# Attention in which ScalarE sums the exponentials of the first 1024 keys, and the maximum product leads each step

## Chip, cores and metric

The kernel runs on one core of a Trainium2 chip. The metric is device time in microseconds for one launch; the kernel before takes 4751.12 us (median).

## What is computed

A transformer layer over 4096 tokens of width 512 in fp32: attention with 16 heads of width 32 that share one key and one value head, then a mixture of 16 experts and a shared expert. The change touches the attention alone:

```python
q = q * cos + _rotate_half(q) * sin          # 16 heads
k = k * cos + _rotate_half(k) * sin          # one head for all
scores = jnp.matmul(q, jnp.swapaxes(k, -1, -2)) * hd ** (-0.5)
attn = jax.nn.softmax(scores, axis=-1)       # over 4096 keys
out = jnp.matmul(attn, v)
x = x + ga * (out.reshape(B, T, E) @ w_out)
```

## The kernel before

Phases run one after another: projection, attention, routing, shared expert, experts. `attention_phase` works in 128 **units**: 8 blocks of 512 queries times 16 heads (`unit(b, s, ...)`, s the head; four heads make a turn, v = s % 4). A unit has 16 **steps** j, each with two key tiles of 128 keys, so 32 tiles for the 4096 keys.

Every score is computed twice. `max_product` (L649) puts queries on the partitions: 128 queries by 512 keys into one of the four banks of `ps_max`. There are 32 in a unit: four query tiles of eight products, numbered 0 to 7 here. VectorE reduces each one to a maximum (`reduce_chunk`, L740) and TensorE takes a bank again once its reduction is done (L701). They run 7 steps ahead (`LEAD`): step j works on query tile (j+7)//4 of the unit that follows. After the last one, `split_maxima` (L747 to L750) makes the negative maxima, which SyncE copies into two extra rows of `q_ext`. `score` (L656) puts keys on the partitions: 128 keys by 512 queries, the maximum already subtracted, into a ring of three banks `ps_s`. ScalarE takes the exponential into `probs` (L635), and a score waits for the exponential of three scores before.

`weigh_group` (L664) multiplies the exponentials of eight key tiles by the values, at the steps j with j % 4 == 1 (`VISIT`); four products with 32 columns each run side by side. The sum over keys, the softmax's denominator, has two parts: GpSimd adds the `probs` of steps 0 to 10 pair by pair (L587, ten additions a unit), and `add_weights` (L677), at step 5 of the next unit, sums that result (two halves) and the ten remaining key tiles on TensorE, twelve halves in all, with a stationary operand of ones, into a bank of the `ps_s` ring. ScalarE copies the weighed values out at step 2 of the next unit (`copy_acc`, L604) and the sums at key tile 12 (`copy_sums`, L612). SyncE moves both into place; for each turn VectorE merges them (`merge_acc`, L758), inverts the sums and multiplies (`scale`, L770). In four heads of a block, TensorE also projects a tile of the block before (L683). Each engine runs its own stream in the order in which it is written, so an instruction that waits holds back all behind it.

Of the kernel before, what the change touches and what calls it, by code (L numbers as in the profile page):

```python
# [14 lines left out]
P = 128  # L15
# [35 lines left out]
SUM_VISIT = 5  # L51
SUM_AT = 2 * (SUM_VISIT + 1)
O_STEP = 3
POOL_PAIRS = 11
# [3 lines left out]
MERGES = {(0, 5): (0, 1), (0, 9): (2,), (1, 5): (3,)}  # L58
# [367 lines left out]
def attention_phase(nc, sem, kept, x, w_out, x2, q_parts, inv_rows, k_ext, v_ext, xg, out):  # L426


    with ExitStack() as ctx:
# [5 lines left out]
        chunk_max = [sb(f"chunk_max{n}", [P, TPB, CHUNKS]) for n in range(2)]  # L435
        neg_pair = sb("neg_pair", [P, TPB, 2])
# [5 lines left out]
        acc_parts = sb("acc_parts", [P, 4, BLK])  # L442
        sum_parts = sb("sum_parts", [P, 4, BLK // HD])
# [22 lines left out]
        inv_stored, inv_spread = sem("inv_stored"), sem("inv_spread")  # L466
        o_done, x2_ready, vstep = sem("o_done"), sem("x2_ready"), sem("vstep2")
# [22 lines left out]
        def tail_sum_event():  # L490
            return UNITS * EVENTS - 1

# [18 lines left out]
        def _(sp):  # L511
# [25 lines left out]
            def finish(u, v, n, copied_sums):  # L537

                sp.wait_ge(acc_copied, u + 1)
                move(acc_copy[n], acc_parts, v, HD, acc_moved[n])  # L540
                sp.wait_ge(exp_done, copied_sums)
                move(sum_copy[n], sum_parts, v, 1, sum_moved[n])

            def unit(b, s, first, last):
                u, v, n = b * H + s, s % HPI, s % 2
                if not first:
                    before = (s - 1) % HPI
                    if not (last and s + HPI - 1 >= H):
                        sp.wait_ge(s_done, event(u - 1, KT - 1, isinstance(u, int) and u == 1) + 1)
                        load_queries(u + HPI - 1, before)  # L550
                    finish(u - 1, before, 1 - n, sum_event(u - 1) + 1)
                if not (last and s == H - 1):
                    place_maxima(u + 1, (v + 1) % HPI, 1 - n)
                if v == 0 and not (isinstance(u, int) and u == 0):
                    spread_inverses(b * TURNS + s // HPI)
# [10 lines left out]
            place_maxima(0, 0, 0)  # L566
            sp.dma_start(x_in[:, :, :], x_tiles[:, 0:TPB, :]).then_inc(xin_loaded, 16)
# [3 lines left out]
            finish(UNITS - 1, HPI - 1, (UNITS - 1) % 2, tail_sum_event() + 1)  # L571
# [7 lines left out]
        def _(pool):  # L579
            def unit(b, s, first, last):  # L580
                u, n = b * H + s, s % 2
                for i in range(1, POOL_PAIRS):
                    pool.wait_ge(exp_done, event(u, 2 * i + 1, first) + 1)
                    if i >= 2:
                        pool.wait_ge(pool_step, u * (POOL_PAIRS - 1) + i - 1)
                    before = probs[0] if i == 1 else pool_sum[n]
                    pool.tensor_tensor(pool_sum[n][:, :], before[:, :], probs[i][:, :], ALU.add).then_inc(pool_step, 1)  # L587
# [5 lines left out]
            by_blocks(pool, unit)  # L593

        @block.scalar
        def _(act):
            def copy_acc(u, n, group):

                if group is not None:
                    act.wait_ge(acc_merged, 2 * group)  # L600
# [5 lines left out]
            def copy_sums(u, n, at, place, group):  # L606
                if group is not None:
                    act.wait_ge(sum_merged, group)
# [10 lines left out]

            def unit(b, s, first, last):  # L620
                u, n = b * H + s, s % 2
                halves[1 - n] = b * (H // 2) + (s - 1 - (1 - n)) // 2
                group = b * TURNS + s // HPI if s % HPI == 1 and not (isinstance(b, int) and b == 0 and s == 1) else None
                for j in range(PAIRS):
                    if j % GP == 0 and not first:
                        act.wait_ge(group_weighed, (u - 1) * GROUPS + j // GP + 1)
                        act.wait_ge(pool_step, (u - 1) * (POOL_PAIRS - 1) + min(j + GP, POOL_PAIRS) - 1)
                    if j == VISIT + 1 and not first:
                        copy_acc(u - 1, 1 - n, group)
                    for m in range(2):  # L630
                        kt = 2 * j + m
                        if kt == SUM_AT and not first:
# [3 lines left out]
                                       ACT.Exp, scale=SCALE).then_inc(exp_done, 1)  # L636

            act.wait_ge(blank_zero, 1)
            act.activation(exp_warm[:, :], blank[:, 0, 0:1], ACT.Exp)
            by_blocks(act, unit)  # L640
# [4 lines left out]
        def _(pe):  # L645
            def max_product(n, i):
# [3 lines left out]
                          k_ext[0:QROWS, part * BLK:(part + 1) * BLK], start=True, stop=True).then_inc(m_done, 1)  # L650

# [17 lines left out]
            def add_weights(u, n, at, place):  # L669

                pe.wait_ge(exp_done, at - RING + 1)
                pe.wait_ge(pool_step, (u + 1) * (POOL_PAIRS - 1))
                halves = [probs[kt // 2][:, (kt % 2) * BLK:(kt % 2 + 1) * BLK] for kt in range(2 * POOL_PAIRS, KT)]
# [47 lines left out]
            for i in range(KT + 2 * LEAD):  # L721
                if i % KT == 0:
                    pe.wait_ge(q_loaded[i // KT], 48)
                if i >= 4:
                    pe.wait_ge(max_done, i - 3)
# [10 lines left out]
        def _(ve):  # L736
            chain = Chain(ve, vstep)

            def reduce_chunk(n, i):
                ve.tensor_reduce(chunk_max[n][:, i // CHUNKS, i % CHUNKS:i % CHUNKS + 1], ps_max[:, i % 4, :], AX.X, ALU.max).then_inc(max_done, 1)  # L740

            def split_maxima(u, n, placed):

                ve.wait_ge(max_done, (u + 1) * KT)
# [3 lines left out]
                ve.tensor_reduce(neg_pair[:, :, 0], chunk_max[n][:, :, :], AX.X, ALU.max, negate=True)  # L748
                chain.step(ve.tensor_reduce(neg_pair[:, :, 1].bitcast(F32R), chunk_max[n][:, :, :], AX.X, ALU.max))
                ve.tensor_reduce(max_parts[n][:, 1, :].bitcast(F32), neg_pair[:, :, :], AX.X, ALU.add).then_inc(parts_ready, 1)  # L750

            def merge_acc(group, half):

                at = slice(half * BLK // 2, (half + 1) * BLK // 2)
# [730 lines left out]
```

## Time and profile before

| | us |
|---|---|
| median of 3 runs | 4751.12 |
| lowest, highest | 4749.62, 9082.75 |
| profiled execution | 4746.4 |
| its span (first to last instruction) | 4744.7 |
| TensorE busy in it | 4521.3 |
| GpSimd, VectorE, ScalarE busy | 3345.3, 3173.3, 2399.2 |

The profile is of one execution. Busy time counts instructions in the engine; matrix products overlap one another, so the spacing of their starts says more than their length. PEld is the loading of a product's stationary operand, which runs beside the product before it.

### The profile page before, as it was taken

The numbers are of one execution on the slowest core, as the hardware profiler recorded it, in microseconds if no ns is written. First come the engines' busy times: TensorE is split into PE (matmuls) and PEld (weight loads), VectorE is DVE, ScalarE is ACT, GpSimd is POOL, SyncE is SP. The second block draws the span as 40 slices with busy tenths as digits, with TensorE's granted clock in tenths as the row PEclk, the third lists the DMA queues.
The fourth block names the chain that finished last, engine by engine and source line by source line (L and its number), as shares of the span: only waits on it lengthen the run. The fifth ranks groups of instructions, "written<-read, shape, count | busy, mean of one in ns | idle before, by whom it ended". The sixth has DMA issues, their size and how long they took to land. (4 is left out here: it accounts for less than half of the span.)

```text
span 4744.7 us, 79438 instructions
## 1 busy us (share of the span) xinstructions
PE 4521.3 (95%) x23064; PEld 2709.0 (57%) x23064; DVE 3173.3 (67%) x5606; ACT 2399.2 (51%) x4818; POOL 3345.3 (71%) x1734
## 2 busy tenths in 40 slices
PE   6879999999999999999999999999999858999898
PEld 4546666665666666656666666566666423333476
DVE  4468887788788878877887888788778453222122
ACT  1326666666666656656666666566666540000111
POOL 1339998898889889988988898899889706600011
PEclk9979999999999999999999999999999979999999
DMA  4221111100010001001000100010010033111464
GB/s 156 79 80 41 44 42 28 37 22 22 20 41 22 21 21 40 22 22 37 21 22 20 41 22 22 19 40 23 20 37 23 15 104 108 36 35 35 164 191 100
DMA packets 194158, 224.85 MB, mean 47 GB/s; under 512 B 100221, under 2 KB 100221, under 8 KB 193216
## 3 DMA queue, kind: packets, MB, share of 16 engines
q1 hardware_dynamic: 177296, 195.10, 13.8%
q0 software_dynamic: 14848, 17.12, 1.6%
q10 hardware_dynamic: 1584, 7.47, 0.4%
q8 instruction: 200, 3.28, 0.3%
q14 instruction: 230, 1.88, 0.1%
HBM read 124.31 MB, written 86.07 MB: 44 GB/s over the span
## 5 line engine op out<-in xcount | busy, mean ns | idle before, releaser
L587 POOL TENSOR_TENSOR pool_sum<-pool_sum,probs 128x1024 f32<-128x1024 f32 x1152 | 2755.8, 2392 | 245.3 <-ACT probs L635 152.9
L740 DVE TENSOR_REDUCE chunk_max<-ps_max 128x1 f32<-128x512 f32 x4096 | 2508.2, 681 | 577.4 <-PE ps_max L649 576.3
L635 ACT ACTIVATE probs<-ps_s 128x512 f32<-128x512 f32 x4096 | 2066.4, 624 | 603.8 <-PE ps_s L656 603.5
L656 PE MATMUL ps_s<-q_ext,k_ext 98*128 98x512 f32 x4096 | 1706.8, 417 | 17.3 <-issue 15.9
L649 PE MATMUL ps_max<-k_ext,q_ext 96*128 96x512 f32 x4096 | 1649.1, 405 | 14.4 <-DVE chunk_max L740 9.5
L649 PEld LDWEIGHTS ps_max<-k_ext,q_ext 96*128 96x128 f32 x4096 | 1267.5, 309 | 169.5 <-DVE chunk_max L740 27.8
L656 PEld LDWEIGHTS ps_s<-q_ext,k_ext 98*128 98x128 f32 x4096 | 777.4, 190 | 472.9 <-issue 450.7
L664 PE MATMUL ps_acc<-probs,v_ext 128*32 128x512 f32 x8192 | 990.7, 601 | 1.0 <-ACT probs L635 1.0
L664 PEld LDWEIGHTS ps_acc<-probs,v_ext 128*32 128x32 f32 x8192 | 214.5, 109 | 441.3 <-issue 440.0
L587 POOL TENSOR_TENSOR pool_sum<-probs 128x1024 f32<-128x1024 f32 x128 | 304.2, 2377 | 177.6 <-ACT probs L635 177.3
L677 PE MATMUL ps_s<-probs,v_ext 128*32 128x512 f32 x2560 | 351.3, 592 | 0.7 <-POOL pool_sum L587 0.7
L612 ACT ACTIVATE sum_copy<-ps_s 128x512 f32<-128x512 f32 x128 | 76.5, 597 | 497.7 <-PE ps_s L677 470.3
L1192 ACT ACTIVATE sig<-ps_g 128x512 f32<-128x512 f32 (+1 forms) x48 | 28.6, 596 | 433.2 <-PE ps_g L1208 433.2
L677 PEld LDWEIGHTS ps_s<-probs,v_ext 128*32 128x32 f32 x2560 | 96.5, 110 | 230.7 <-issue 230.4
L1315 POOL MEMSET nothing<- 128x2 int32 x1 | 0.1, 100 | 320.0 <-POOLq L1100 320.0
L1218 PE MATMUL ps_d<-sw_dn,mid 128*128 128x512 f32 (+1 forms) x384 | 184.6, 628 | 17.7 <-DVE mid L1242 17.7
L1208 PE MATMUL ps_g<-h_all,sw_in 128*128 x384 | 175.5, 600 | 18.1 <-PEq L854 18.1
L203 POOL TENSOR_TENSOR early<-by_cos,by_sin 128x256 f32<-128x256 f32 x64 | 46.8, 731 | 202.1 <-DVE by_sin L381 202.1
L293 PE MATMUL ps_qkv<-w_attn_sb,h_t 128*128 128x64 f32 (+1 forms) x512 | 152.7, 442 | 24.9 <-ACT h_t L223 24.9
L604 ACT ACTIVATE acc_copy<-ps_acc 128x512 f32<-128x512 f32 x128 | 76.5, 598 | 191.3 <-PE ps_acc L664 181.3
L758 DVE TENSOR_REDUCE weighed<-acc_parts 128x256 f32<-128x1024 f32 x64 | 127.1, 2026 | 41.3 <-DMA acc_parts<-acc_copy 41.3
L1313 POOL TENSOR_TENSOR add_to<-slot_rows,nothing 128x2 int32<-128x2 int32 x16 | 3.0, 187 | 211.3 <-DVE e_out L1416 207.3
(173 smaller groups left out, 2516.8 us busy)
## 6 DMA issues: line engine op xcount, KB each, us to landing
acc_parts<-acc_copy SPq DMA_DIRECT2D x512, 64.0 KB, 2.0
q_ext<-q_part SPq DMA_DIRECT2D x384, 64.0 KB, 1.9
q_part<-early SPq DMA_DIRECT2D x16, 1024.0 KB, 5.6
wg<-in_L_ffn_w_gate_dram SPq DMA_DIRECT2D x16, 704.0 KB, 5.3
wu<-in_L_ffn_w_up_dram SPq DMA_DIRECT2D x16, 704.0 KB, 7.7
x_row<-x SPq DMA_DIRECT2D x34, 256.0 KB, 2.6
xg<-blank SPq DMA_DIRECT2D x16, 529.0 KB, 3.2
slot_rows<-xg SPq DMA_DIRECT2D x16, 529.0 KB, 3.9
```

Of the source, the lines that this page charges most:

```text
L293: last = pe.matmul(ps_qkv[n][:, lo:hi], h_t[n][:, k, :], w_sb[:, k, lo:hi], start=(k == 0), stop=(k == KC - 1))
L587: pool.tensor_tensor(pool_sum[n][:, :], before[:, :], probs[i][:, :], ALU.add).then_inc(pool_step, 1)
L604: act.activation(acc_copy[n][:, :], ps_acc[:, :], ACT.Copy).then_inc(acc_copied, 1)
L635: act.activation(probs[j][:, m * BLK:(m + 1) * BLK], ps_s[:, place_of(kt, first), :], ACT.Exp, scale=SCALE).then_inc(exp_done, 1)
L649: pe.matmul(ps_max[:, i % 4, :], q_ext[n][0:QROWS, :].rearrange("r (p j) -> r p j", j=TPB)[:, :, j], k_ext[0:QROWS, part * BLK:(part + 1) ...
L656: pe.matmul(ps_s[:, place_of(kt, first), :], k_ext[:, kt * P:(kt + 1) * P], q_ext[v][:, :], start=True, stop=True).then_inc(s_done, 1)
L664: last = pe.matmul(ps_acc[HD * c:HD * (c + 1), :], v_ext[:, kt, 0:HD], probs[kt // 2][:, (kt % 2) * BLK:(kt % 2 + 1) * BLK], start=(g == 0 ...
L677: last = pe.matmul(ps_s[HD * c:HD * (c + 1), place, :], v_ext[:, 0, HD:2 * HD], moving, start=(i < 4), stop=(i >= len(halves) - 4))
L740: ve.tensor_reduce(chunk_max[n][:, i // CHUNKS, i % CHUNKS:i % CHUNKS + 1], ps_max[:, i % 4, :], AX.X, ALU.max).then_inc(max_done, 1)
L758: ve.tensor_reduce(weighed[:, at], acc_parts[:, :, at].rearrange("p c n -> p n c"), AX.X, ALU.add).then_inc(acc_merged, 1)
L1208: last = pe.matmul(bank[:, :], w_in[:, k, at:at + P], h_all[:, k, bass.ds(b * BLK, BLK)], start=(k == 0), stop=(k == KC - 1))
L1218: last = pe.matmul(ps_d[j % 2][:, :], mid[0:M, f, j * P:(j + 1) * P], w_dn[0:M, f, :], start=(f == 0), stop=(f == FT))
```

## The change

ScalarE sums the exponentials of the first 1024 keys from `ps_max` itself. Products 0 and 1 of a query tile stay in banks 0 and 1; VectorE reduces both in one instruction of 1024 columns (28 reductions a unit for 32); ScalarE makes a bias from that maximum, takes the exponential of the 1024 columns with an accumulated sum per query (`sum_first`, the elements go to `unused`), and only then are the two banks free (`free_bank`). Four such pairs run in each unit, behind the exponentials of the steps with j % 4 == 1. One more small exponential a unit (`find_factor`) brings the sum from that maximum to the row's final one; GpSimd multiplies it in (`scale_first`).

GpSimd's ten additions now take steps 4 to 14, and `add_weights` is left with four halves and goes to step 9 (`copy_sums` to key tile 20). In each step the maximum product now comes ahead of the score. `split_maxima` has two more small reductions; the merge is in four parts instead of two; the `scale` of a turn moves from VectorE to GpSimd; `acc_parts` and `sum_parts` are doubled; SyncE moves two more small tiles a unit and orders its copies anew. The expert phase, whose weights and rows already are in four buffers, is not in the diff.

```diff
-POOL_PAIRS = 11
+POOL_FIRST = 4
+POOL_LAST = 14
-SUM_VISIT = 5
+SUM_VISIT = 9
-MERGES = {(0, 5): (0, 1), (0, 9): (2,), (1, 5): (3,)}
+MERGES = {(0, 5): (0,), (0, 9): (1,), (0, 13): (2,), (1, 1): (4,), (1, 5): (3,)}
 # ScalarE
+            def sum_first(u, n, t, moved):
+                act.wait_ge(max_done, u * REDUCES + t * (CHUNKS - 1) + 1)
+                act.activation(first_bias[t % 2][:, :], chunk_max[n][:, t, 0:1], ACT.Copy, scale=-SCALE).then_inc(bias_ready, 1)
+                if moved is not None:
+                    act.wait_ge(first_moved[n], 32 * moved)
+                act.wait_ge(bias_ready, u * TPB + t + 1)
+                act.activation(unused[:, :], ps_max[:, 0:2, :].rearrange("p a n -> p (a n)"), ACT.Exp, bias=first_bias[t % 2][:, :],
+                               scale=SCALE, accum_out=first_sum[n][:, t:t + 1]).then_inc(first_summed, 1)
...
+                    if j == PAIRS - LEAD + 1 and not (last and s == H - 1):
+                        find_factor(u + 1, 1 - n)
...
+                    if j % GP == VISIT and not (last and s + ahead >= H):
...
+                        sum_first(u + ahead, m, jj // GP, moved)
 # TensorE
+            def free_bank(u, i):
+                if 0 <= (i - 4) % CHUNKS < 2:
+                    pe.wait_ge(first_summed, u * TPB + (i - 4) // CHUNKS + 1)
+                else:
+                    pe.wait_ge(max_done, u * REDUCES + reduced(i - 4))
...
-                halves = [probs[kt // 2][:, (kt % 2) * BLK:(kt % 2 + 1) * BLK] for kt in range(2 * POOL_PAIRS, KT)]
+                halves = [probs[kt // 2][:, (kt % 2) * BLK:(kt % 2 + 1) * BLK] for kt in range(2 * POOL_LAST + 2, KT)]
...
-                    score(u, v, 2 * j, first)
...
-                        if m:
-                            score(u, v, 2 * j + 1, first)
                         if maxima:
...
-                            pe.wait_ge(max_done, (u + 1) * KT + 2 * (j + LEAD) + m - 3)
+                            free_bank(u + ahead, 2 * jj + m)
                             max_product((v + ahead) % HPI, 2 * jj + m)
+                        score(u, v, 2 * j + m, first)
 # VectorE
+                if part < 2:
+                    ve.tensor_reduce(chunk_max[n][:, t, 0:1], ps_max[:, 0:2, :].rearrange("p a n -> p (a n)"), AX.X, ALU.max).then_inc(max_done, 1)
 # GpSimd
+                    if i == POOL_SCALES and v == 1 and not (early and turn == 0):
+                        scale(b * TURNS + turn - 1, (turn - 1) % TURNS, b * TPB if turn == 1 and not early else None)
```

## Rows read from the trace of the kernel before

**Rows 1.** The page's busy time, share of the span and count.

```profile
PE 4521.3 (95%) x23064; PEld 2709.0 (57%) x23064; DVE 3173.3 (67%) x5606; ACT 2399.2 (51%) x4818; POOL 3345.3 (71%) x1734
```

**Rows 2.** Groups by line and form: busy us, mean ns, idle before.

```profile
L656 PE MATMUL ps_s<-q_ext,k_ext 98*128 98x512 f32 x4096 | 1706.8, 417 | 17.3 <-issue 15.9 <-ACT probs L635 1.2
L649 PE MATMUL ps_max<-k_ext,q_ext 96*128 96x512 f32 x4096 | 1649.1, 405 | 14.4 <-DVE chunk_max L740 9.5 <-DMA q_ext<-q_part 4.9
```

**Rows 3.** Timeline of one unit, TensorE: start us, length us, engine and line.

```profile
2002.23 0.50 PE L656 MATMUL ps_s<-q_ext,k_ext 98*128 98x512 f32 x1
...
2002.57 0.40 PE L649 MATMUL ps_max<-k_ext,q_ext 96*128 96x512 f32 x1
...
2005.88 0.40 PE L649 MATMUL ps_max<-k_ext,q_ext 96*128 96x512 f32 x1
...
2008.06 0.50 PE L656 MATMUL ps_s<-q_ext,k_ext 98*128 98x512 f32 x1
...
2017.55 0.40 PE L649 MATMUL ps_max<-k_ext,q_ext 96*128 96x512 f32 x1
...
2022.32 0.50 PE L656 MATMUL ps_s<-q_ext,k_ext 98*128 98x512 f32 x1
...
2028.13 0.50 PE L656 MATMUL ps_s<-q_ext,k_ext 98*128 98x512 f32 x1
```

**Rows 4.** The same unit on the other engines.

```profile
1999.58 1.28 DVE L740 TENSOR_REDUCE chunk_max<-ps_max 128x1 f32<-128x512 f32 x2
1999.73 12.26 POOL L587 TENSOR_TENSOR pool_sum<-pool_sum,probs 128x1024 f32<-128x1024 f32 x5
...
2001.40 1.29 DVE L740 TENSOR_REDUCE chunk_max<-ps_max 128x1 f32<-128x512 f32 x2
...
2002.77 4.03 ACT L635 ACTIVATE probs<-ps_s 128x512 f32<-128x512 f32 x8 [1.71 <-PE ps_s L656]
...
2003.01 4.88 DVE L740 TENSOR_REDUCE chunk_max<-ps_max 128x1 f32<-128x512 f32 x8 [0.32 <-PE ps_max L649]
...
2015.85 14.68 POOL L587 TENSOR_TENSOR pool_sum<-pool_sum,probs 128x1024 f32<-128x1024 f32 x6 [0.77 <-ACT probs L635]
...
2017.07 0.40 PE L649 MATMUL ps_max<-k_ext,q_ext 96*128 96x512 f32 x1
2017.21 0.19 PEld L656 LDWEIGHTS ps_s<-q_ext,k_ext 98*128 98x128 f32 x1
2017.31 0.41 PE L656 MATMUL ps_s<-q_ext,k_ext 98*128 98x512 f32 x1
```

**Rows 5.** A late maximum product in another unit's timeline.

```profile
2057.97 1.27 DVE L740 TENSOR_REDUCE chunk_max<-ps_max 128x1 f32<-128x512 f32 x2
...
2058.69 0.31 PEld L649 LDWEIGHTS ps_max<-k_ext,q_ext 96*128 96x128 f32 x1 [0.17 <-DVE chunk_max L740]
```

**Rows 6.** Groups by line and form, from all phases: nearest prices.

```profile
L758 DVE TENSOR_REDUCE weighed<-acc_parts 128x256 f32<-128x1024 f32 x64 | 127.1, 2026 | 41.3 <-DMA acc_parts<-acc_copy 41.3
...
L770 DVE TENSOR_TENSOR att_t<-weighed,inv_sum 128x512 f32<-128x512 f32 x31 | 48.1, 1550 | 0.0
...
L203 POOL TENSOR_TENSOR early<-by_cos,by_sin 128x256 f32<-128x256 f32 x64 | 46.8, 731 | 202.1 <-DVE by_sin L381 202.1
...
L1336 ACT ACTIVATE slot_cols<-ps_x,mod_cols 128x256 f32<-128x256 f32 x64 | 30.9, 562 | 47.2 <-PE ps_x L1360 47.2
...
L1192 ACT ACTIVATE sig<-ps_g 128x512 f32<-128x512 f32 x40 | 23.9, 597 | 383.0 <-PE ps_g L1208 383.0
...
L775 DVE TENSOR_TENSOR x_out<-ps_acc,x_in 128x512 f32<-128x512 f32 x28 | 19.4, 692 | 66.5 <-PE ps_acc L683 66.5
...
L1406 DVE TENSOR_TENSOR esig<-ps_gu,esig 128x256 f32<-128x256 f32 x32 | 13.6, 424 | 101.5 <-ACT esig L1346 101.5
L1346 ACT ACTIVATE esig<-ps_gu 128x256 f32<-128x256 f32 x32 | 12.3, 384 | 165.3 <-PE ps_gu L1372 165.3
```

**Rows 7.** One line's instructions: durations in ns, least, median, most.

```profile
L639 ACT ACTIVATE exp_warm<-blank x1: 203/203/203, 288.1 to 288.1; 128x1 f32<-128x1 f32 x1
```

More of the change, by code:

```diff
@@ L550, in unit @@
                         load_queries(u + HPI - 1, before)
-                    finish(u - 1, before, 1 - n, sum_event(u - 1) + 1)
+                    turn_before = (s - 1) // HPI % 2
+                    move_acc(u - 1, before, 1 - n, turn_before)
+                if v == 1 and not (isinstance(u, int) and u == 1):
+                    spread_inverses(b * TURNS + s // HPI)
                 if not (last and s == H - 1):
                     place_maxima(u + 1, (v + 1) % HPI, 1 - n)
-                if v == 0 and not (isinstance(u, int) and u == 0):
-                    spread_inverses(b * TURNS + s // HPI)
+                    move_first(u + 1, (v + 1) % HPI, 1 - n, (s + 1) // HPI % 2)
+                if not first:
+                    move_sums(before, 1 - n, turn_before, sum_event(u - 1) + 1)
                 if isinstance(b, int) and b == 0:
@@ L636, in unit @@
                                        ACT.Exp, scale=SCALE).then_inc(exp_done, 1)
+                    ahead, jj = (1, j + LEAD) if j < PAIRS - LEAD else (2, j + LEAD - PAIRS)
+                    if j % GP == VISIT and not (last and s + ahead >= H):
+                        w, m = s + ahead, (n + ahead) % 2
+                        moved = None
+                        if jj == 0 and not (isinstance(b, int) and b == 0 and w < 2):
+                            moved = b * (H // 2) + (w - m) // 2
+                        sum_first(u + ahead, m, jj // GP, moved)
             act.wait_ge(blank_zero, 1)
             act.activation(exp_warm[:, :], blank[:, 0, 0:1], ACT.Exp)
+            for t in range(TPB):
+                sum_first(0, 0, t, None)
+            find_factor(0, 0)
+            for t in range(LEAD // GP + 1):
+                sum_first(1, 1, t, None)
             by_blocks(act, unit)
@@ L747, in split_maxima @@
                 ve.tensor_reduce(max_parts[n][:, 0, :], chunk_max[n][:, :, :], AX.X, ALU.max, negate=True)
[L748 to L754, printed above, removed]
-                if half == 0:
+                ve.tensor_reduce(neg_parts[:, :, 0], chunk_max[n][:, :, :], AX.X, ALU.max, negate=True)
@@ new lines, in split_maxima, with merge_acc @@
+                ve.tensor_reduce(neg_parts[:, :, 2], chunk_max[n][:, :, 0:1], AX.X, ALU.max)
+                chain.step(ve.tensor_reduce(neg_parts[:, :, 1].bitcast(F32R), chunk_max[n][:, :, :], AX.X, ALU.max))
+                ve.tensor_reduce(max_parts[n][:, 1, :].bitcast(F32), neg_parts[:, :, 0:2], AX.X, ALU.add).then_inc(parts_ready, 1)
+                ve.tensor_reduce(below[n][:, :], neg_parts[:, :, 0::2], AX.X, ALU.add).then_inc(below_ready, 1)
+            def merge_acc(group, g, i):
+                at = slice(i * P, (i + 1) * P)
+                if i == 0:
@@ L756, in merge_acc @@
                     for n in range(2):
                         ve.wait_ge(acc_moved[n], 128 * (group + 1))
-                ve.tensor_reduce(weighed[:, at], acc_parts[:, :, at].rearrange("p c n -> p n c"), AX.X, ALU.add).then_inc(acc_merged, 1)
-            def invert(group):
+                    if not (isinstance(group, int) and group == 0):
+                        ve.wait_ge(att_ready, group)
+                ve.tensor_reduce(weighed[:, at], acc_parts[g][:, :, at].rearrange("p c n -> p n c"), AX.X, ALU.add).then_inc(acc_merged, 1)
@@ L835, in _ @@
             group = NB * TURNS - 1
-            merge_acc(group, 0)
-            merge_acc(group, 1)
-            invert(group)
-            ve.wait_ge(acc_merged, 2 * (group + 1))
+            for i in range(TPB):
+                merge_acc(group, (TURNS - 1) % 2, i)
+            invert(group, (TURNS - 1) % 2)
+            ve.wait_ge(acc_merged, TPB * (group + 1))
             ve.wait_ge(inv_spread, 16 * HPI * (group + 1))
```

119 lines of the change are left out of this document (81 added, 38 removed).

## Prediction

> **What bounds the kernel now.** I read the busy shares first, then the groups by line, then the timeline of one unit. TensorE is busy 95% of the span [rows 1], and its two large groups, 4096 scores and 4096 maximum products, stand idle for 17.3 and 14.4 us in all [rows 2]. It waits for nobody, so the time is what it is given to do. The timeline gives the prices by the starts [rows 3]. Sixteen products run from 2002.23 to the sixteenth at 2005.88: the second comes 0.34 behind the first, the others 0.235 apart. From that last product over a weigh group to the next product are 2.18 us (to 2008.06). A cycle of four steps is 5.83 us. Where `add_weights` follows the weigh group, 2017.55 to 2022.32 are 4.77 us, so `add_weights` costs 4.77 - 2.18 = 2.59. Four cycles and that make 25.91, and the unit from 2002.23 to 2028.13 takes 25.90.
>
> The helpers are near, though. GpSimd takes 12.26 us for five additions, 2.45 each, and had 0.77 us idle ahead of one run [rows 4]: ten are 24.5 of 25.9. ScalarE's eight exponentials take 4.03 and VectorE's eight reductions 4.88 [rows 4]; with 0.6 and 0.67 for the last one, these are 0.49 and 0.60 apiece in a row, where TensorE gives one each 0.47 and pauses in the weigh group only.
>
> **The gain.** `add_weights` falls from twelve halves to four: 2.59 x 4/12 = 0.86, a saving of 1.73 us a unit. A unit would be 24.18 and, over 128 units, 221 us would go. TensorE's products are otherwise the same in number; their order alone costs nothing, as both kinds run at 0.235.
>
> **What is added, on ScalarE and in a chain.** I count from the first product behind a weigh group (t = 0). In the new order the products stand at: m2 0, s2 0.34, m3 0.58, s3 0.81, m4 1.05, s4 1.28, m5 1.52, s5 1.75, m6 1.99, s6 2.22, m7 2.46, s7 2.69, then m0 2.93, s0 3.16, m1 3.40, s1 3.63, and m2 again at 5.83. Others can read a product 0.44 after its start (2002.57 to 2003.01, 0.54 for the first: 2002.23 to 2002.77) [rows 3, 4]. A product's stationary operand is wanted when the product before it starts.
>
> m4 needs bank 0, which now goes through a chain: m1 done, a 1024-column reduction, the bias, the long exponential. Its prices:
> - Reduction of 1024: two of 512 take 1.28 from start to end [rows 4]; one instruction saves the second's fixed part, 0.60 less 512 columns at (0.692 - 0.424)/256 [rows 6], so 1.21, and VectorE is free after 1.14.
> - Handover from engine to engine: a reduction from 2057.97 to 2058.64, the load that waits at 2058.69: 0.05 [rows 5].
> - Bias, 128x1: 0.20, the smallest exponential [rows 7].
> - Exponential of 1024 columns: 256 take 0.384 and 512 take 0.597, so 1024 take 1.02; two operands per partition raise 256 to 0.562, so one adds 0.09: 1.11 [rows 6].
> - Reading the accumulated sum: no row has one. From below nothing, from above a small instruction of its own, 0.20 [rows 7]. I take 0.10, between them.
>
> From the reduction's end until TensorE sees the bank free: 0.05 + 0.20 + 0.05 + 1.11 + 0.10 + 0.05 = **1.56** (1.46 to 1.66). ScalarE can start its next exponential 1.41 after that end, as those in a row overlap by 0.11. The Trainium skill (ScalarE: Activation LUTs, What ACT_TABLE_LOAD costs) gives an exponential with a bias per partition 280 ns + 0.833 ns per column: an estimate of 1.13 by that page, which would add some 5 us in all; no row shows one of 1024 columns.
>
> **Where it lands on the path.** VectorE, undisturbed, reduces m2 from 0.54, m7 to 4.14, and then the pair from 4.14 (m1 was readable at 3.84) to 5.35, which is -0.48 of the next cycle. The bank is free at -0.48 + 1.56 = 1.08; m4's operand is wanted at 0.81. A late maximum product delays all by as much. A late score has 0.12 free: in rows 4 the operand came 0.14 behind the product before, and the score still 0.24 behind it. If a cycle was stretched by over 0.30, the pair starts as soon as m1 is readable and ends at -0.78: free at 0.78, just in time.
>
> On ScalarE the two copies now stand behind a long exponential, and the exponential of s2 behind the copy. s5 may not start before that one is done.
> - Steps 2 to 5: ScalarE free at -0.48 + 1.41 = 0.93, `copy_acc` 0.49, exponential of s2 from 1.42 to 2.02, s5's operand at 2.07 against 1.52 + 0.12. Late by 0.43, and 0.02 for each of four more scores, as ScalarE takes 0.49 to TensorE's 0.47: **0.51**.
> - Steps 6 to 9: stretched before, so m4 and s5 are in time: 0. But `split_maxima` stands ahead of the next pair. It takes 0.54 now (2000.86 to 2001.40 [rows 4]), with two more small ones about 0.8. The pair ends at 6.15, and the cycle, with `add_weights`, is 6.69: -0.54.
> - Steps 10 to 13: ScalarE free at 0.87, `find_factor` 0.20 and `copy_sums` 0.49, s2's exponential from 1.56 to 2.16, s5's operand at 2.21 against 1.64, and 0.08: **0.65**.
> - Steps 14 to 1: stretched before: 0.
>
> 1.16 of the 1.73 us go back. The unit is 24.18 + 1.16 = 25.34, 0.56 under before; over 128 units, 72 us. The first 46 products run through the same chain with nothing beside them; each eight take 1.56 + 1.21 + four reductions, some 0.7 of handing over, 5.9, for eight reductions' 4.8: six times 1.1, 7 us to pay, once. That makes 4746.4 - 72 + 7 = 4681 against the profiled execution; the median lies 5 above it: **4686 us**.
>
> **Edits that I cost at nothing, and their cover.** The merge's parts are of half the columns, 1.0 us each by L758 [rows 6], and stand behind the pair's reduction, while the weigh group runs. Uncovered they would cost 4 us a turn, 1 a unit. The 28 reductions are no slower than the 32. GpSimd: `scale` is 128x512, between 0.73 for 256 and 2.45 for 1024 columns, 1.3 a turn [rows 4, 6], with `scale_first` under 0.4 a unit: 24.9 against 25.34. Its ten additions start at about 9.5 us of a unit, behind the exponential of step 5, and end at 34; `add_weights` waits for them at about 41, so a lag of 7 us is covered, and behind it wait all of TensorE's products. SyncE's `move_first` waits for step 10, with only `move_sums` behind it; `spread_inverses` now stands ahead of `place_maxima`, at step 1 against step 8, and TensorE waits for the maxima at the next unit's start only. Were it later than that, the whole unit would wait.
>
> **Rivals.**
> - *The gain is kept.* If sum and bias are quicker than I took them, or ScalarE's copies overlap better, no stall remains: 24.18 a unit, 4751 - 221 + 7 = **4537**. For it speaks that ScalarE has 1.7 us idle in the weigh pause [rows 4]; against it, that each pair's wait for VectorE stands in just that pause.
> - *GpSimd is the bound.* The Trainium skill (GPSIMD Engine Reference, Engine selection) says to keep elementwise work on two inputs off GpSimd, where it is about 2x slower; the move of `scale` goes against it. By rows, GpSimd's 24.9 a unit would then set the pace once the stalls are gone: 25.9 - 24.9 = 1.0, 128 us, **4630**. Against it: in four of sixteen heads the projection gives it time to catch up. On VectorE `scale` takes 1.55 [rows 6], so GpSimd is the cheaper place here.
> - *Slower: the long exponential sets each cycle.* If the chain is not 1.56 but over 1.59, the other two cycles stall as well. At 1.86 these two lose 0.27 each (-0.78 + 1.86 - 0.81), and those with a copy, by the same steps, 0.54 and 0.68: 1.76, and the gain is gone. From there each 0.1 costs 0.4 a unit; at 2.1, 2.7 a unit are lost, 1.0 more than saved: 4751 + 128 + 7 = **4886**. For it speaks that the accumulated sum has no row; against it, that all other parts of the chain have near ones.
>
> **Chances.** Within 2% is about what a measurement of this kernel can tell from no change, 4656 to 4846. Partial give-back, 4630 to 4755: 0.60, of which 0.12 below 4656. Gain kept or GpSimd's bound, below 4656: 0.23. Longer chain within 2%: 0.07; over it: 0.10. So faster 0.35, same 0.55, slower 0.10. The range 4580 to 4800 leaves out the better half of the kept gain and most of the slow case.
>
> **What would show it.** L677's count falls to a third. Units of 25.3 us, with operand loads of L656 waiting for L635 and L612 just behind steps 2 and 10, about 0.5 and 0.65 us each, and hardly one of L649 waiting for ScalarE. If every cycle shows L649 waiting for the long exponential, the chain is longer than I took it. If `add_weights` waits for L587's successor, GpSimd is the bound. If units are 24.2, the give-back was wrong.

## The result, and the profile after

The changed kernel takes **4685.34 us** (median; 4681.74 to 4689.61), beside 4751.66 for the kernel before on the same chip: a ratio of 0.9865, 95% interval 0.9849 to 0.988. That is 1.35% faster: clear of no change by its interval, within the 2% called "same", and 0.7 us from the number predicted. One execution of the kernel before, of 9082.75 us, was in a slow state; it counts in the median 4751.66 but not in the ratio, which is of fast executions alone. Two terms of the sum were off, in opposite directions; below, each is measured by itself.

The line of the page that answers to [rows 1], and the groups that answer to [rows 2, 6] (columns as there):

```profile
PE 4434.4 (95%) x21016; PEld 2631.9 (56%) x21016; DVE 3127.5 (67%) x5383; ACT 3101.2 (66%) x6482; POOL 3378.4 (72%) x1797
```

```profile
L635 POOL TENSOR_TENSOR pool_sum<-pool_sum,probs 128x1024 f32<-128x1024 f32 x1152 | 2746.5, 2384 | 153.0 <-ACT probs L704 53.7 <-POOL pool_sum L635 1.0
...
L829 DVE TENSOR_REDUCE chunk_max<-ps_max 128x1 f32<-128x1024 f32 x512 | 623.7, 1218 | 6.5 <-PE ps_max L730 5.4
L679 ACT ACTIVATE unused<-ps_max,first_bias 128x1024 f32<-128x1024 f32 x512 | 570.9, 1115 | 19.2 <-ACT first_bias L675 1.0
...
L853 DVE TENSOR_REDUCE weighed<-acc_parts 128x128 f32<-128x512 f32 x128 | 137.3, 1074 | 43.6 <-issue 40.7 <-DMA acc_parts<-acc_copy 3.0
...
L675 ACT ACTIVATE first_bias<-chunk_max 128x1 f32<-128x1 f32 x512 | 104.0, 203 | 325.6 <-DVE chunk_max L829 301.3
...
L679 ACT ACTIVATION_READ_ACCUMULATOR unused<-ps_max,first_bias 128x1 f32 x512 | 98.4, 192 | 0.0
...
L622 POOL TENSOR_TENSOR att_t<-weighed,inv_sum 128x512 f32<-128x512 f32 x31 | 39.6, 1279 | 0.0
```

TensorE has 2048 products fewer; ScalarE is 702 us busier, and now as busy as VectorE. The prices worked out ahead were near: the pair's reduction 1.218 us (1.21 said), the long exponential 1.115 (1.11), the merge's part 1.07 (1.0), `scale` on GpSimd 1.28 (1.3).

I measure a **unit** by the first scores of two units in a row, as the median over blocks 1 to 6 and heads 1 and 6 to 14, in which nothing is projected: 25.88 us before, **25.25** after; predicted were 25.90 and 25.34. The sum over the trace, first to last score: 326.5 to 3766.7 before, 335.5 to 3697.2 after, which is 78.5 us less. From the first product to the first score it is 36.9 before and 45.4 after, 8.5 more. What follows the last score takes 978.0 and 982.8, 4.8 more. -78.5 + 8.5 + 4.8 = -65.2; the spans, 4744.7 and 4680.0, differ by 64.7, as the first product comes 0.5 later.

A cycle with `copy_acc` (steps 2 to 5) in an undisturbed unit, timeline of TensorE and ScalarE:

```profile
1436.59 1.12 ACT L679 ACTIVATE unused<-ps_max,first_bias 128x1024 f32<-128x1024 f32 x1
...
1436.80 0.63 PE L730 MATMUL ps_max<-k_ext,q_ext 96*128 96x512 f32 x1
1437.00 0.21 PEld L745 LDWEIGHTS ps_s<-q_ext,k_ext 98*128 98x128 f32 x1
1437.26 0.41 PE L745 MATMUL ps_s<-q_ext,k_ext 98*128 98x512 f32 x1
...
1437.50 0.39 PE L730 MATMUL ps_max<-k_ext,q_ext 96*128 96x512 f32 x1
...
1437.61 0.20 ACT L679 ACTIVATION_READ_ACCUMULATOR unused<-ps_max,first_bias 128x1 f32 x1
1437.70 0.59 ACT L655 ACTIVATE acc_copy<-ps_acc 128x512 f32<-128x512 f32 x1
1437.73 0.39 PE L745 MATMUL ps_s<-q_ext,k_ext 98*128 98x512 f32 x1
1437.85 0.31 PEld L730 LDWEIGHTS ps_max<-k_ext,q_ext 96*128 96x128 f32 x1 [0.16 <-ACT unused L679]
1437.97 0.51 PE L730 MATMUL ps_max<-k_ext,q_ext 96*128 96x512 f32 x1
...
1438.18 1.57 ACT L704 ACTIVATE probs<-ps_s 128x512 f32<-128x512 f32 x3
1438.31 0.40 PE L745 MATMUL ps_s<-q_ext,k_ext 98*128 98x512 f32 x1
...
1438.55 0.40 PE L730 MATMUL ps_max<-k_ext,q_ext 96*128 96x512 f32 x1
1438.83 0.19 PEld L745 LDWEIGHTS ps_s<-q_ext,k_ext 98*128 98x128 f32 x1 [0.20 <-ACT probs L704]
```

Three things are to be seen. The second product stands 0.46 behind the first (1436.80, 1437.26), where [rows 3] had 0.34. m4's operand waits 0.16 us for the long exponential, and the product behind m4 stands 0.34 off (1437.97, 1438.31) instead of 0.235. s5's operand waits 0.20 us for the first exponential behind the copy; it loads 2.03 us after m2's start, and 2.07 was worked out.

The cycle with `find_factor` and `copy_sums` (steps 10 to 13):

```profile
2000.94 0.20 ACT L684 ACTIVATE factor<-below 128x4 f32<-128x4 f32 x1
2001.04 0.59 ACT L663 ACTIVATE sum_copy<-ps_s 128x512 f32<-128x512 f32 x1
...
2001.68 0.19 PEld L745 LDWEIGHTS ps_s<-q_ext,k_ext 98*128 98x128 f32 x1 [0.28 <-ACT sum_copy L663]
```

Here s4 waits, for the copy itself, because the sums lie in a bank of its ring. And the factor takes the copy's start back by 0.10, not by 0.20. The Trainium skill (ScalarE: Activation LUTs, What ACT_TABLE_LOAD costs) says that activations in a row overlap by some 93 ns; these rows agree.

The table of waits has these (us in all, times, longest):

```profile
PEld ps_max L730 <- ACT unused L679: 52.6, 157, 11.9
...
PEld ps_s L745 <- ACT probs L704: 36.4, 151, 0.8
PEld ps_s L745 <- ACT sum_copy L663: 33.4, 125, 0.5
```

Each comes about once in a unit (there are 128): 122 of the first and 122 of the second stand in steps 2 to 5, all of the third in steps 10 to 13. So two of the four cycles stall, not all four. The longest, 11.9 us, is in the first products, ahead of the first score. One sign of the prediction did not hold, "hardly one of L649 waiting for ScalarE": m4 waits so once a unit. The prediction's own steps had that bank free at 1.08 and wanted at 0.81, and only the later s5 was priced.

The end of the phase, after and (second fence) before:

```profile
3697.19 0.49 PE L745 MATMUL ps_s<-q_ext,k_ext 98*128 98x512 f32 x1 [0.22 <-ACT probs L704]
...
3710.70 0.22 POOL L615 TENSOR_TENSOR sum_parts<-first_parts 128x16 f32<-128x16 f32 x1
...
3710.89 1.07 PE L766 MATMUL ps_s<-probs,v_ext 128*32 128x512 f32 x2 [10.31 <-POOL pool_sum L635]
...
3717.11 0.29 DVE L860 TENSOR_REDUCE sums<-sum_parts 128x16 f32<-128x80 f32 x1 [8.09 <-DMA sum_parts<-sum_copy]
```

```profile
3766.66 0.51 PE L656 MATMUL ps_s<-q_ext,k_ext 98*128 98x512 f32 x1 [0.23 <-ACT probs L635]
...
3770.79 2.34 PE L677 MATMUL ps_s<-probs,v_ext 128*32 128x512 f32 x18 [0.74 <-POOL pool_sum L587]
...
3778.32 0.25 DVE L764 TENSOR_REDUCE sums<-sum_parts 128x16 f32<-128x64 f32 x1
```

GpSimd adds up to step 14 now. In the last unit, with no unit behind it, `add_weights` waits 10.31 us for the additions, where it waited 0.74, and the sums are added up 19.9 us behind the last score instead of 11.7. Of these 8.3 us (3717.11 - 3697.19 against 3778.32 - 3766.66) 4.8 are left at the end of the span, because what follows the sums ran 3.5 shorter in this execution. That part I take for chance: from the last `x_out` of the attention to the end are 944.5 us before and 940.8 after, and over all thirteen kernels here, whose code there is the same, it is 940.8 to 941.2 in four and 943.9 to 945.1 in nine, with versions of the changed kernel in both groups.

### The profile page after: what moved, and what is told of

It is laid out like the page before. It is cut to its first block and busy times, and to the rows that moved or that the text cites. A ratio compares the mean times of both kernels' runs of the same rounds, so it can differ in the third digit from the quotient of the medians.

```text
span 4680.0 us, 76686 instructions
## 1 busy us (share of the span) xinstructions
PE 4434.4 (95%) x21016; PEld 2631.9 (56%) x21016; DVE 3127.5 (67%) x5383; ACT 3101.2 (66%) x6482; POOL 3378.4 (72%) x1797
## 5 line engine op out<-in xcount | busy, mean ns | idle before, releaser
L831 DVE TENSOR_REDUCE chunk_max<-ps_max 128x1 f32<-128x512 f32 x3072 | 1889.3, 683 | 530.1 <-PE ps_max L730 530.0
L730 PE MATMUL ps_max<-k_ext,q_ext 96*128 96x512 f32 x4096 | 1788.4, 439 | 43.9 <-ACT unused L679 22.0
L745 PE MATMUL ps_s<-q_ext,k_ext 98*128 98x512 f32 x4096 | 1681.2, 411 | 1.2 <-ACT probs L704 1.0
L745 PEld LDWEIGHTS ps_s<-q_ext,k_ext 98*128 98x128 f32 x4096 | 789.7, 193 | 144.0 <-ACT probs L704 36.4
L829 DVE TENSOR_REDUCE chunk_max<-ps_max 128x1 f32<-128x1024 f32 x512 | 623.7, 1218 | 6.5 <-PE ps_max L730 5.4
L679 ACT ACTIVATE unused<-ps_max,first_bias 128x1024 f32<-128x1024 f32 x512 | 570.9, 1115 | 19.2 <-ACT first_bias L675 1.0
L675 ACT ACTIVATE first_bias<-chunk_max 128x1 f32<-128x1 f32 x512 | 104.0, 203 | 325.6 <-DVE chunk_max L829 301.3
L298 PE MATMUL ps_qkv<-w_attn_sb,h_t 128*128 128x64 f32 (+1 forms) x512 | 152.9, 443 | 24.9 <-ACT h_t L228 24.9
L853 DVE TENSOR_REDUCE weighed<-acc_parts 128x128 f32<-128x512 f32 x128 | 137.3, 1074 | 43.6 <-issue 40.7
L1438 ACT ACTIVATE esig<-ps_gu 128x256 f32<-128x256 f32 (+1 forms) x48 | 18.4, 383 | 214.3 <-PE ps_gu L1464 214.3
```

The costliest lines, as they stand in the source:

```text
L298: last = pe.matmul(ps_qkv[n][:, lo:hi], h_t[n][:, k, :], w_sb[:, k, lo:hi], start=(k == 0), stop=(k == KC - 1))
L679: act.activation(unused[:, :], ps_max[:, 0:2, :].rearrange("p a n -> p (a n)"), ACT.Exp, bias=first_bias[t % 2][:, :], scale=SCALE, accum_ ...
L730: pe.matmul(ps_max[:, i % 4, :], q_ext[n][0:QROWS, :].rearrange("r (p j) -> r p j", j=TPB)[:, :, j], k_ext[0:QROWS, part * BLK:(part + 1) ...
L745: pe.matmul(ps_s[:, place_of(kt, first), :], k_ext[:, kt * P:(kt + 1) * P], q_ext[v][:, :], start=True, stop=True).then_inc(s_done, 1)
L829: ve.tensor_reduce(chunk_max[n][:, t, 0:1], ps_max[:, 0:2, :].rearrange("p a n -> p (a n)"), AX.X, ALU.max).then_inc(max_done, 1)
L831: ve.tensor_reduce(chunk_max[n][:, t, part - 1:part], ps_max[:, i % 4, :], AX.X, ALU.max).then_inc(max_done, 1)
```

## The experiments

All ratios are to the kernel before, run on the same chip. The unit is the spacing above. Both kernels with four halves, the short exponential and the short copies leave out a part of the sums, as their expectations say: they measure a term and are no alternatives.

| kernel | us | ratio, 95% | unit, us |
|---|---|---|---|
| before | 4751.66 | 1 | 25.88 |
| after | 4685.34 | 0.9865 (0.9849 to 0.988) | 25.25 |
| before, four halves | 4610.86 | 0.9711 (0.969 to 0.9732) | 24.18 |
| the same, merges apart | 4586.61 | 0.9651 (0.9637 to 0.9666) | 24.18 |
| before, maximum first | 4802.48 | 1.0114 (1.0096 to 1.0132) | 26.31 |
| after, short exponential | 4605.08 | 0.9699 (0.9678 to 0.972) | 24.58 |
| after, short copies | 4634.41 | 0.9759 (0.974 to 0.9779) | 24.85 |
| after, longer chain | 4733.38 | 0.9968 (0.9953 to 0.9983) | 25.61 |
| after, score first | 4772.07 | 1.0049 (1.0031 to 1.0067) | 25.95 |
| after, both products lead | 4691.30 | 0.9876 (0.986 to 0.9893) | 25.28 |
| after, sums ahead | 4657.07 | 0.9805 (0.9788 to 0.9821) | 24.96 |
| and bias on VectorE | **4649.33** | 0.9785 (0.977 to 0.98) | 24.92 |
| and score first behind three weigh groups | 4665.52 | 0.982 (0.9806 to 0.9833) | 25.08 |

A unit by its four cycles, from the first product behind a weigh group to the next such product, in us (medians, the same blocks, heads 1 and 6 to 13). The copies stand in the first and the third, `add_weights` at the end of the second:

| kernel | steps 2 to 5 | 6 to 9 | 10 to 13 | 14 to 1 |
|---|---|---|---|---|
| predicted for after | 6.34 | 6.69 | 6.48 | 5.83 |
| after | 6.26 | 6.80 | 6.24 | 5.95 |
| after, short exponential | 5.93 | 6.79 | 5.94 | 5.93 |
| after, short copies | 5.95 | 6.90 | 5.95 | 6.05 |
| after, longer chain | 6.44 | 6.81 | 6.41 | 5.95 |
| after, score first | 6.60 | 6.83 | 6.57 | 5.97 |

**The gain by itself.** The kernel before, with `add_weights` cut to four halves:

```diff
-                                       ACT.Exp, scale=SCALE).then_inc(exp_done, 1)
+                                       ACT.Exp, scale=SCALE / 64).then_inc(exp_done, 1)
...
-                halves = [probs[kt // 2][:, (kt % 2) * BLK:(kt % 2 + 1) * BLK] for kt in range(2 * POOL_PAIRS, KT)]
+                halves = [probs[kt // 2][:, (kt % 2) * BLK:(kt % 2 + 1) * BLK] for kt in range(KT - 2, KT)]
```

> The kernel before with add_weights cut to four halves (two key tiles and GpSimd's two) and nothing else: it leaves eight key tiles out of the softmax's sum, and the exponentials' scale is divided by 64 so that no sum becomes zero. It measures the gain alone. Prediction and both theories: 1.73 us a unit go, units of 24.17, about 4746 - 221 = 4525 us. Rival, GpSimd sets the pace at ten additions of 2.45: units of 24.5 or more, 4570 us.

The unit fell by 25.88 - 24.18 = 1.70 us, to the very length of the sum; yet the time missed 4525 by 86 us. The first unit of each turn, heads 0, 4, 8 and 12, did not come down with the others: over the phase these hold 75 of the 86 us. In heads 8 and 12 the gap between scores 17 and 18 is 1.97 us in most blocks instead of 0.47, and in each of the 31 turns with a merge the maximum product there waits for VectorE's reduction (1.14 us in the mean). Two merges of 2.03 us stand in a row at step 5, and the long `add_weights` there had hidden them. A second kernel puts them apart:

```diff
-MERGES = {(0, 5): (0, 1), (0, 9): (2,), (1, 5): (3,)}
+MERGES = {(0, 5): (0,), (0, 9): (1,), (0, 13): (2,), (1, 5): (3,)}
```

> The kernel before with add_weights left with four of its twelve halves, as in the run of four halves (4610.9 us), so eight key tiles are left out of the denominator, with the same smaller scale of the exponential (1/64), and the two parts of VectorE's merge at step 5 are now spread over steps 5 and 9, the third at step 13. Theory: what held that run back from 4525 us were the two merges of 2.03 us in a row in the first unit of a turn, which the shortened unit no longer covers; apart, the weigh pauses cover most of each, and the time is about 4570 us or less. Rival: GpSimd's ten additions were what held it: 4610 us again.

It came 24 us lower, not 41: the time of 4570 was missed, and the rival's 4610 too. The stretch is gone at step 5, but in heads 8 and 12 the gap between scores 25 and 26 is now 1.54 us, so behind the plain weigh group of step 9 one whole merge is not hidden either. The first units of the turns still hold 48 us. So it is the merges in the main, and not GpSimd, whose additions are the same in both. GpSimd is near, though: in the last unit `add_weights` waits 6.2 us for it in either kernel, and in block 0, where nothing is projected, 0.2 to 0.8 us in some units. In the changed kernel the parts are half as long (L853, 1.07 us), and the first units of its turns in which nothing is projected, heads 8 and 12, are 25.23: the cover that the prediction named holds there. The second units (heads 1, 9 and 13) are 25.34 to 25.58, by one gap in steps 10 to 13, which no run takes apart.

**The order by itself.** The kernel before with each maximum product ahead of its score:

```diff
-                    score(u, v, 2 * j, first)
...
-                        if m:
-                            score(u, v, 2 * j + 1, first)
...
+                        score(u, v, 2 * j + m, first)
```

> The kernel before with the maximum product ahead of the score in each step and nothing else. As predicted (the order costs nothing): 4751 us. Theory of the order's price (behind each weigh group the first product's operand load is the longer one, 0.31 instead of 0.19, with nothing beside it; the second product then starts 0.46 instead of 0.34 behind the first): four times 0.12 a unit, 58 us, about 4809 us.

The order costs 26.31 - 25.88 = 0.43 us a unit, 55 us in all, where the prediction had nothing. Behind a weigh group (L649 is the maximum product there):

```profile
2030.12 0.31 PEld L649 LDWEIGHTS ps_max<-k_ext,q_ext 96*128 96x128 f32 x1 [0.84 <-DVE chunk_max L738]
2030.13 0.62 PE L649 MATMUL ps_max<-k_ext,q_ext 96*128 96x512 f32 x1
2030.34 0.21 PEld L656 LDWEIGHTS ps_s<-q_ext,k_ext 98*128 98x128 f32 x1
2030.59 0.40 PE L656 MATMUL ps_s<-q_ext,k_ext 98*128 98x512 f32 x1
...
2030.82 0.39 PE L649 MATMUL ps_max<-k_ext,q_ext 96*128 96x512 f32 x1
```

The operand of a maximum product takes 0.31 us to load, that of a score 0.19 [rows 5, 4], and the first load behind a weigh group starts with its own product (2030.12, 2030.13), not beside the one before. The first product's row is longer by the same 0.12 (0.62 for 0.50), and 0.46 stands here for 0.34, four times a unit: 0.12 x 4 = 0.48 (0.43 in the unit). From the third product on both orders run at 0.235, and that alone was what the prediction looked at.

**The give-back.** Two kernels each shorten one of the things that ScalarE does behind a pair's reduction: the exponential over 64 columns instead of 1024, or both copies over 16 columns instead of 512.

```diff
-                act.activation(unused[:, :], ps_max[:, 0:2, :].rearrange("p a n -> p (a n)"), ACT.Exp, bias=first_bias[t % 2][:, :],
-                               scale=SCALE, accum_out=first_sum[n][:, t:t + 1]).then_inc(first_summed, 1)
+                act.activation(unused[:, 0:64], ps_max[:, 0, 0:64], ACT.Exp, bias=first_bias[t % 2][:, :],
+                               scale=0.0, accum_out=first_sum[n][:, t:t + 1]).then_inc(first_summed, 1)
...
```

> The changed kernel with ScalarE's long exponential over 64 columns instead of 1024, at scale zero: it leaves out most of the first keys' sum and its right value. The chain is some 0.8 us shorter and ScalarE has 3.2 us a unit less to do. Theory of two prices: the copies' 0.57 goes, the order's 0.47 stays, units of 24.65, about 4610 us. If the give-back was the copies' alone: units of 24.2, 4550 us. Rival, GpSimd's pace behind it: units of 24.9, about 4640 us, with add_weights waiting for GpSimd.

```diff
-                act.activation(acc_copy[n][:, :], ps_acc[:, :], ACT.Copy).then_inc(acc_copied, 1)
+                act.activation(acc_copy[n][:, 0:16], ps_acc[:, 0:16], ACT.Copy).then_inc(acc_copied, 1)
...
-                act.activation(sum_copy[n][:, :], ps_s[:, place, :], ACT.Copy).then_inc(exp_done, 1)
+                act.activation(sum_copy[n][:, 0:16], ps_s[:, place, 0:16], ACT.Copy).then_inc(exp_done, 1)
```

> The changed kernel with copy_acc and copy_sums over 16 columns instead of 512: most of the weighed values and sums are left out. It takes 0.4 us from each copy on ScalarE and leaves the long exponentials whole. Theory (what is left of the give-back are the two copies behind the long exponential, 0.32 and 0.25 a unit): nearly all of it goes, units of 24.7, about 4625 us. Rival (the long exponential alone sets the pace, the copies do not matter): 4685 us.

GpSimd fills both copies with ones once, ahead of the phase.

The first expectation held. Without the long exponential a unit is 24.58, which is the gain and the order alone: 25.88 - 1.70 + 0.43 = 24.61. So the exponential and what it makes late cost 25.25 - 24.58 = 0.67 a unit, nearly all of it in the two cycles with a copy (0.33 and 0.30). The second held in part: with short copies 0.40 of the 0.67 goes, not nearly all. The two cycles with a copy come down to order alone, but the other two are no longer "stretched before", and now it is their m4 that waits 0.16 us for the long exponential: 0.11 and 0.12 more.

A unit of 24.58 is also shorter than GpSimd's 24.9, which was to be a bound. The price was right. In heads 6 to 9 of the short exponential GpSimd makes no pause, and its first additions of units are these:

```profile
1317.28 2.40 POOL L635 TENSOR_TENSOR pool_sum<-probs 128x1024 f32<-128x1024 f32 x1
...
1341.79 2.41 POOL L635 TENSOR_TENSOR pool_sum<-probs 128x1024 f32<-128x1024 f32 x1
...
1416.70 2.40 POOL L635 TENSOR_TENSOR pool_sum<-probs 128x1024 f32<-128x1024 f32 x1
```

Four units take 99.42 us, 24.86 each, for TensorE's 24.58: an addition lasts 2.384, but 0.08 lie between two of them. GpSimd falls back by 1.1 us a turn and catches up in the heads with a projection, whose units are longer. Where nothing is projected, in block 0, it does set this kernel's pace: there heads 9 to 15 take 25.1 to 26.1 a unit, and `add_weights` waits up to 1.31 us for it.

**The chain's length.** Two more small instructions ahead of the bias:

```diff
+                for k in range(2):
+                    act.activation(unused[:, k:k + 1], chunk_max[n][:, t, 0:1], ACT.Copy, scale=-SCALE)
```

> The changed kernel with two more small ScalarE instructions ahead of each bias, some 0.2 us more in the chain from the maximum to the freed banks. Theory: the two cycles with a copy lose 0.2 each, the other two, where the banks come free about 0.2 ahead of need, next to nothing: 0.4 a unit, about 4735 us. Rival, the chain is hidden: 4685 us. Rival, it is on the path in each cycle: 0.8 a unit, about 4785 us.

The theory held: +0.36 a unit, and 268 loads of maximum products wait for the long exponential instead of 157. It stands in the two cycles with a copy (0.18 and 0.17 longer); the other two are as long as they were. So the slower rival, in which every cycle stalls, did not show even with some 0.2 us more in the chain.

**The order in the new kernel.** The score back ahead of the maximum product:

```diff
+                        score(u, v, 2 * j + m, first)
                         if maxima:
...
-                        score(u, v, 2 * j + m, first)
```

> The changed kernel with the score ahead of the maximum product again, and nothing else. Theory of two prices (order 0.47 a unit, copies behind the long exponential 0.57): the order's 0.47 goes, but the scores reach the copies 0.35 earlier and wait as first predicted, 1.16 a unit: units of 25.2 to 25.4, 4680 to 4705 us, within 0.5% of the changed kernel. Rival, the order is a price for nothing: units of 24.8, 4625 us. Rival, the lead is what keeps the chain in time: each of four cycles 0.1 to 0.2 longer, units of 25.7, 4745 us.

Neither the theory nor a rival held. It is slower by 0.70 a unit, although 0.43 must have come back: with the scores one place earlier, 1.13 more is lost, some 0.9 of it in the two cycles with a copy. The waits of PE's loads, of this kernel:

```profile
PEld ps_s L745 <- ACT probs L704: 96.0, 164, 0.8
PEld ps_s L745 <- ACT sum_copy L663: 95.7, 127, 1.1
```

So the order that costs 0.43 pays for itself here. Going further in that direction, both products of a step ahead of both scores, by a loop of their own for the scores:

```diff
+                    for m in range(2):
                         score(u, v, 2 * j + m, first)
```

> The changed kernel with both maximum products of a step ahead of both scores. The pair is complete 0.235 earlier, and every second pair of scores comes 0.235 later. Theory (time between the pair and the scores that need ScalarE is what the lead buys): most of the copies' 0.57 a unit goes, 0.3 to 0.4 a unit, about 4640 us. Rival: two long operand loads of 0.31 in a row do not fit into 0.235 each, up to 0.07 sixteen times a unit, 1.1 a unit, up to 4825 us.

```profile
PEld ps_s L745 <- ACT probs L704: 268.7, 1211, 0.8
```

This theory failed: m4 no longer matters, but scores in pairs wait for exponentials over the whole unit (1211 loads instead of 151), and nothing is won.

**Towards a better kernel.** In step 9 `add_weights` goes ahead of the weigh group, and `copy_sums` ahead of the long exponential:

```diff
-                        if kt == SUM_AT and not first:
-                            copy_sums(u - 1, 1 - n, sum_event(u - 1), SUM_PLACE, group)
...
+                    if j == SUM_VISIT and not first:
+                        copy_sums(u - 1, 1 - n, sum_event(u - 1), SUM_PLACE, group)
...
+                    if j == SUM_VISIT and not first:
+                        add_weights(u - 1, 1 - n, sum_event(u - 1), SUM_PLACE)
...
-                    if j == SUM_VISIT and not first:
-                        add_weights(u - 1, 1 - n, sum_event(u - 1), SUM_PLACE)
```

> The changed kernel with add_weights ahead of the weigh group in step 9 and copy_sums ahead of the long exponential, where ScalarE waits for VectorE anyway. Theory: the stall of steps 10 to 13, 0.25 a unit, goes: 32 us, about 4653 us. Rival: the copy delays the chain by its 0.5, the maximum product waits instead, no gain or a loss up to 30 us.

It does: 24.96 a unit, and the wait for `sum_copy` is gone. Then the bias by VectorE, behind its own reduction:

```diff
-                act.activation(first_bias[t % 2][:, :], chunk_max[n][:, t, 0:1], ACT.Copy, scale=-SCALE).then_inc(bias_ready, 1)
...
+                    ve.wait_ge(max_done, done)
+                    ve.tensor_scalar(first_bias[t % 2][:, :], chunk_max[n][:, t, 0:1], -SCALE, None, ALU.mult).then_inc(bias_ready, 1)
```

> The version with the sums ahead (4657 us, 24.95 us a unit), and besides VectorE makes the bias of the long exponential right behind the reduction of the pair, in place of ScalarE. Theory: ScalarE has 0.2 us less in each cycle of four steps, and what still stalls a unit stands at the two copies behind the long exponential, where ScalarE is late; so the units come down by 0.2 to 0.3 us, to about 24.7, some 4627 us. Rival: VectorE's small instruction has to wait for its own reduction and hands over once more, so the chain is as long as before, and VectorE loses what ScalarE wins: 4657 us, 24.95 a unit.

```profile
1425.02 1.22 DVE L827 TENSOR_REDUCE chunk_max<-ps_max 128x1 f32<-128x1024 f32 x1
...
1426.27 0.15 DVE L829 TENSOR_SCALAR first_bias<-chunk_max 128x1 f32<-128x1 f32 x1
1426.45 1.11 ACT L677 ACTIVATE unused<-ps_max,first_bias 128x1024 f32<-128x1024 f32 x1 [0.77 <-DVE first_bias L829]
```

From the reduction's end (1426.24) to the long exponential are 0.21 us, where ScalarE's own bias made it 0.27 (1436.32 to 1436.59, from the reduction at 1435.11 of 1.21). By the medians of 512 it is 0.22 for 0.27: the bias takes 0.15 instead of 0.20, and both handovers, of 0.03 each, stay. m4 is in time in this cycle, but s5 waits 0.20 us as before. The theory's 0.2 to 0.3 a unit failed: the unit fell by 0.04, and the intervals of the two times overlap. Last, the score ahead for the first product behind three of the weigh groups:

```diff
+                        lead = step != VISIT + 1 or m or j == VISIT + 1
+                        if not lead:
+                            score(u, v, 2 * j + m, first)
...
-                        score(u, v, 2 * j + m, first)
...
+                        if lead:
+                            score(u, v, 2 * j + m, first)
```

> The same with the bias on VectorE, and besides the score comes ahead of the maximum product again for the first product behind the weigh group of steps 5, 9 and 13 (not of step 1, and nowhere else). Theory: that first product's successor loses 0.11 us when the maximum product leads; three of four come back, 0.34 us a unit, some 43 us less than without it: about 4590 to 4607 us. Rival: what the first product gains is lost again by the scores behind it, which then wait for the exponentials that come after the long one, as when the score led in every step: no gain, or up to 40 us more than without it.

The rival's time held, 16 us slower, but not its mechanism. Behind each of those groups two gaps between scores shrink by 0.46 and grow by 0.34, the 0.12 that was wanted, but three later gaps of the unit grow by 0.13, 0.16 and 0.21. In all three it is a maximum product that waits. The last two are m4's, for the long exponential, as in this row of steps 10 to 13:

```profile
1395.65 0.19 PEld L743 LDWEIGHTS ps_s<-q_ext,k_ext 98*128 98x128 f32 x1 [0.84 <-issue]
...
1396.65 0.31 PEld L728 LDWEIGHTS ps_max<-k_ext,q_ext 96*128 96x128 f32 x1 [0.22 <-ACT unused L677]
```

m4's operand is now wanted 0.12 earlier, and its bank is free 1.00 us behind the first product (1395.65). Such waits are 301 in all, 21 without this edit; at the gap of 0.13 there are 82 waits for VectorE's reductions, 13 without this edit. Loads of scores that wait for exponentials are 244 instead of 152, but the 94 in steps 6 to 9 are the 0.84 us of the weigh group itself, which every first load behind one shows. The best kernel is thus the one with the sums ahead and the bias on VectorE, 4649.33 us; the sums ahead give 28 of the 36 us.

## Why the prediction came out, and where its steps missed

| term, us a unit | predicted | measured | by |
|---|---|---|---|
| `add_weights`, eight halves fewer | -1.73 | -1.70 | four halves alone |
| maximum product first | 0 | +0.43 | order alone |
| copies behind the long exponential | +1.16 | +0.67 | after against short exponential |
| net | -0.56 | -0.63 | units |
| **us in all:** first to last score | -72 | -78.5 | timelines |
| start of the phase | +7 | +8.5 | first product to first score |
| last score to the end | 0 | +4.8 (8.3 - 3.5) | timelines |

The three measured terms add up to -0.60; the -0.03 to the net are left over, 24.61 against 24.58.

- *The gain* was right, and so were the prices of the reduction, the bias and the exponential. The chain from the pair's reduction to the free bank was 1.52 us in a cycle without a copy, against 1.56 (the rows below). The accumulated sum, the one part with no row ahead, shows as 0.19 us but starts 0.09 before the exponential ends, so it adds 0.09; 0.10 was taken.

```profile
2023.77 1.22 DVE L829 TENSOR_REDUCE chunk_max<-ps_max 128x1 f32<-128x1024 f32 x1
...
2026.51 0.31 PEld L730 LDWEIGHTS ps_max<-k_ext,q_ext 96*128 96x128 f32 x1 [0.15 <-ACT unused L679]
```

- *"Their order alone costs nothing"* failed, by 0.43 us a unit, 55 us. The step read the spacing in a row and not the first pair behind a pause, though 0.31 and 0.19 for the two loads stood in [rows 4, 5].
- *The copies' 1.16* was too high by 0.49. The place and the mechanism were right. The same 0.12 that the order costs stands ahead of the late products and takes that much from each cycle's wait. In steps 2 to 5 s5's operand comes at 2.03 for 2.07: 0.51 - 0.12 - 0.04 = 0.35, and 0.33 was measured. In steps 10 to 13 it comes at 1.99 (median) for 2.21, of which 0.10 is the factor, which costs 0.10 behind the exponential and not 0.20: 0.65 - 0.12 - 0.22 = 0.31, and 0.30 was measured. In that cycle it is s4 that waits, for the bank of the sums, and s5 only behind it.
- *Luck.* The two misses have opposite signs, -0.49 + 0.43 us a unit, some 63 and 55 us in all, and the start and the end took back 6.3 us of what was left; without the 3.5 us that fell away behind the attention it had been 9.8. That the sum came within 0.7 us is luck; the terms bear out the direction, the gain and the place of the give-back.
- *Rivals.* The gain was not kept. GpSimd is not the bound of the changed kernel: without a pause it takes 24.86 a unit, under 25.25, and with the exponential short a unit still ran at 24.58, as the projecting heads let it catch up. By the Trainium skill (GPSIMD Engine Reference, Engine selection) GpSimd is about 2x slower than VectorE on two inputs. The rows have `scale` at 1.28 us on GpSimd here, against 1.55 on VectorE before [rows 6], each beside other work; the measurement decides for this place. The slower rival did not come: the chain was 1.52, and where it was made longer, only the two cycles with a copy grew, 0.36 a unit.

What is not settled: the start's 1.5 us over the estimate was not taken apart; what varies by 4 us in the phases behind the attention is open; that the late scores explain all of the 1.13 when the score leads is argued from its waits and its cycles and was not tested alone.

## What to carry to other kernels

Where two kinds of products alternate, price the order by the pair behind each pause: there the first operand's load is bare, and the product with the longer load should not lead unless its lead shields something dearer. When work is taken from the engine that sets the pace, ask what it had been hiding: here a shorter `add_weights` laid two merges bare, and the units in which they stand held 75 of the 86 us that were missing. A small instruction moved to another engine stays in its chain with both handovers: 0.05 us of 0.20 were saved here. And an engine that is slower than the pace in most units need not set it, if a few longer units let it catch up: GpSimd's 24.86 a unit beside TensorE's 24.58 here.

## What the runs showed of the hardware

The accumulated sum of an exponential is an instruction of its own in the trace, 192 ns long, and adds 0.09 us. A product whose operand had to wait keeps the one behind it 0.34 us away instead of 0.235, so one late load costs 0.10 more than its own wait. GpSimd's additions took 2.384 us each with 0.08 between two of them (0.14 in block 0), so five in [rows 4], at 2.39 each, come to 12.26. From the end of a reduction to the start of ScalarE's instruction that waits for it were 0.03 us (median of 512).
